# A cross-attention layer on one core: keys and queries prepared one batch further ahead, values through a second buffer

## What was changed

Projections of K and Q, so far made for the next batch, are made for the batch after it, and their tiles, the transposes and the values get new places over all sixteen steps. The values of the next batch are taken out of PSUM into a buffer of their own, `v_next`, and GpSimd copies them to `v_ones` when the batch before has finished with it. The bank of the value product is taken out after the third exponential of the step instead of after the fourth. GpSimd's and SyncE's lists are put in a new order, the statistics and the reciprocal of the sums are placed earlier, and the prologue prepares batch 1 up to its projections.

```diff
-    A_AT = {(0, 2): [("v", 0, 2), ("v", 0, 3)],
-            (1, 1): [("t_out", 1, "k", 0), ("t_out", 1, "k", 1)],
-            (1, 3): [("t_out", 1, "q", 0), ("t_out", 1, "q", 1)],
-            (3, 1): [("proj", 1, "k", 0)], (3, 3): [("proj", 1, "k", 1)],
-            (4, 2): [("proj", 1, "q", 0)], (5, 1): [("proj", 1, "q", 1)],
-            (5, 3): [("t_in", 2, "k", 0)], (6, 2): [("t_in", 2, "k", 1)],
-            (7, 1): [("t_in", 2, "q", 0)], (7, 3): [("t_in", 2, "q", 1)],
-            (13, 3): [("v", 1, 0)], (15, 3): [("v", 1, 1)]}
+    A_AT = {(1, 3): [("v", 1, 0)],
+            (2, 2): [("t_in", 2, "k", 0)], (3, 1): [("t_in", 2, "k", 1)],
+            (3, 3): [("t_in", 2, "q", 0)], (4, 2): [("t_in", 2, "q", 1)],
+            (5, 1): [("v", 1, 1)], (5, 3): [("v", 1, 2)],
+            (6, 2): [("t_out", 2, "k", 0)], (7, 1): [("t_out", 2, "k", 1)], (7, 3): [("v", 1, 3)],
+            (8, 2): [("t_out", 2, "q", 0)], (9, 1): [("t_out", 2, "q", 1)],
+            (12, 2): [("proj", 2, "k", 0)], (13, 3): [("proj", 2, "k", 1)],
+            (14, 2): [("proj", 2, "q", 0)], (15, 3): [("proj", 2, "q", 1)]}
...
+    A_START += [("t_in", 1, n, half) for n in "kq" for half in range(2)]
     A_START += [("proj", 0, n, t) for t in range(CT) for n in "kq"]
-    A_START += [("t_in", 1, n, half) for n in "kq" for half in range(2)]
-    A_START += [("v", 0, c) for c in range(2)]
+    A_START += [("v", 0, c) for c in range(KC)]
+    A_LEAD = {2: [("t_out", 1, "k", t) for t in range(CT)], 3: [("t_out", 1, "q", t) for t in range(CT)],
+              5: [("proj", 1, "k", t) for t in range(CT)], 6: [("proj", 1, "q", t) for t in range(CT)]}
...
+        v_next = sb("v_next", [P, KC, C])
...
# SyncE
-                def batch(b, first=False, last=False, load_more=True):
+                def batch(b, first=False, last=False, load_more=True, spill_more=True):
                     fill_stack(b, NG - 1)
                     if not first:
                         store_pv(b - 1, NG - 1)
-                    if not first:
                         load_ctx(b - 1)
-                    if not last:
-                        spill_q(b + 1)
-                    if not first:
                         spread_inverse(b - 1)
                     store_pv(b, 0)
                     if not last:
                         fill_stack(b + 1, 0)
+                    if load_more:
+                        load(b + 3, "k")
                     if not first:
                         load_q(b - 1)
-                    if load_more:
-                        load(b + 3, "k")
-                        load(b + 3, "q")
-                    store_pv(b, 1)
                     if not last:
                         fill_stack(b + 1, 1)
+                    store_pv(b, 1)
+                    if load_more:
+                        load(b + 3, "q")
+                    if spill_more:
+                        spill_q(b + 2)
+                    if not last:
                         fill_stack(b + 1, 2)
+                    store_pv(b, 2)
                     if not first:
                         store_r(b - 1)
-                    store_pv(b, 2)
...
# GpSimd
                 def ln_split(b, n):
-                    last_read = ("v", b - 1, KC - 1) if n == "k" else ("proj", b - 1, "q", CT - 1)
-                    wait_apart(pool, a_made, a_upto(*last_read))
+                    wait_apart(pool, a_made, a_upto("proj", b - 1, n, CT - 1))
+                    if n == "k":
+                        wait_apart(pool, a_made, a_upto("v", b - 1, KC - 1))
...
+                def place_v(b):
+                    for c in range(KC):
+                        if not zero(b):
+                            wait_apart(pool, pv_made, b * STEPS - KC + c + 1)
+                        wait_apart(pool, a_taken, a_upto("v", b, c))
+                        pool.tensor_copy(v_ones[:, c, :, 0:D],
+                                         v_next[:, c, :].rearrange("p (h d) -> p h d", d=D)).then_inc(v_copied, 1)
+
...
                 def batch(b, first=False, tokens_more=True, load_more=True):
-                    ln_split(b + 1, "k")
-                    ln_split(b + 1, "q")
+                    if not first:
+                        place_v(b)
                     kq_split(b + 1)
+                    if tokens_more:
+                        tokens(b + 2)
                     if first:
                         split_ffw_weights()
                     else:
                         ctx_split(b - 1)
                     if tokens_more:
-                        tokens(b + 2)
+                        ln_split(b + 2, "k")
+                        ln_split(b + 2, "q")
                     if load_more:
                         add_pos(b + 3, "k")
                         add_pos(b + 3, "q")
...
                 tokens(1)
+                place_v(0)
+                ln_split(1, "k")
+                ln_split(1, "q")
                 add_pos(2, "k")
...
# ScalarE
                 def take_v(b, c):
                     if not zero(b):
-                        act.wait_ge(pv_made, b * STEPS + c + 1 - KC)
+                        act.wait_ge(v_copied, (b - 1) * KC + c + 1)
                     act.wait_ge(a_made, a_upto("v", b, c))
-                    act.activation(v_ones[:, c, :, 0:D],
-                                   a_tile("v", b, c)[:, 0:C].rearrange("p (h d) -> p h d", d=D), ACT.Copy
-                                   ).then_inc(a_taken, 1)
+                    act.activation(v_next[:, c, :], a_tile("v", b, c)[:, 0:C], ACT.Copy).then_inc(a_taken, 1)
...
                             for kind, off, *rest in A_AT.get((s, j), ()):
                                 if off < left:
                                     TAKE[kind](b + off, *rest)
-                        if s % KC == 0 and s:
-                            take_pv(b, s // KC - 1)
-                        if s == 0 and not zero(b):
-                            take_pv(b - 1, NG - 1)
+                            if s % KC == 0 and j == context_after(s):
+                                if s:
+                                    take_pv(b, s // KC - 1)
+                                elif not zero(b):
+                                    take_pv(b - 1, NG - 1)
...
# VectorE
-                STATS = {(6, 2): (("k", 0), ("k", 1)), (7, 1): (("k", 2), ("k", 3)),
-                         (8, 2): (("q", 0), ("q", 1)), (9, 1): (("q", 2), ("q", 3))}
-                MEANS = {(7, 3): "k", (9, 3): "q"}
-                INVERT = (4, 2)
+                STATS = {(3, 1): (("k", 0), ("k", 1)), (3, 3): (("k", 2), ("k", 3)),
+                         (4, 2): (("q", 0), ("q", 1)), (5, 1): (("q", 2), ("q", 3))}
+                MEANS = {(4, 0): "k", (5, 3): "q"}
+                INVERT = (3, 1)
...
# TensorE
                     if g == 0:
-                        pe.wait_ge(a_taken, a_upto("v", b, c))
+                        pe.wait_ge(v_copied, b * KC + c + 1)
...
                 for q in range(LEAD):
                     for j in range(HG):
                         max_scores(0, q, j)
                         if (q, j) == (KC + 1, 1):
                             transpose_max(0, 0)
+                    for kind, b, *rest in A_LEAD.get(q, ()):
+                        MAKE_A[kind](b, *rest)
                 batch(0)
```

More of the change, by code:

```diff
@@ L89, in lead @@
         return (b, q) if q < STEPS else (b + 1, q - STEPS)
-    a_order = list(A_START)
+    a_order = A_START + [tile for q in range(LEAD) for tile in A_LEAD.get(q, ())]
     d_order = []
@@ L243, in xattn_kernel @@
         stacked = [sem(f"stacked{g}") for g in range(NG)]
+        v_copied = sem("v_copied")
         mx_hi = sem("mx_hi")
@@ L439, in _ @@
                              allow_slow_non_contiguous=True).then_inc(ffw_weights, DMA)
-                for g in range(NG - 1):
-                    fill_stack(0, g)
+                fill_stack(0, 0)
+                fill_stack(0, 1)
                 spill_q(0)
@@ L444, in _ @@
                 load(2, "q")
+                fill_stack(0, 2)
+                spill_q(1)
                 batch(0, first=True)
@@ L448, in _ @@
                 batch(B - 3, load_more=False)
-                batch(B - 2, load_more=False)
+                batch(B - 2, load_more=False, spill_more=False)
                 sp.wait_ge(r_stored, (B - 2) * DMA)
@@ L452, in _ @@
                 load_r(1, 1)
-                batch(B - 1, last=True, load_more=False)
+                batch(B - 1, last=True, load_more=False, spill_more=False)
                 load_r(2, 0)
@@ L591, in _ @@
                 batch(B - 2, tokens_more=False, load_more=False)
+                place_v(B - 1)
                 ctx_split(B - 2)
@@ L745, in _ @@
                     act.activation(w_split[n][:, 0], w_raw[n], ACT.Copy).then_inc(w_hi_done, 1)
-                for tile in A_START[4:]:
-                    kind, b, *rest = tile
+                for kind, b, *rest in A_START[4:]:
                     TAKE[kind](b, *rest)
```

(14 more changed lines are left out.)

## The program it belongs to

```python
q  = layer_norm(transpose(x + pos),   ln_q_g,  ln_q_b)     # (16, 512, 256)
kv = layer_norm(transpose(ctx + pos), ln_kv_g, ln_kv_b)
Q, K, V = split(q @ Wq), split(kv @ Wk), split(kv @ Wv)    # 16 heads of 16
attn = einsum('bhqd,bhkd->bhqk', Q, K) / sqrt(16)
y = merge(einsum('bhqk,bhkd->bhqd', softmax(attn), V)) @ Wo
r = y + q
h = layer_norm(r, ffn_ln_g, ffn_ln_b)
h = gelu(h @ W1 + b1) @ W2 + b2
return transpose(h + r)
```

## Where the time went without the edit

| | |
|---|---|
| median of 3 runs | 1366.53 us |
| the profiled execution, its own time | 1365.34 us |
| span of its trace | 1363.5 us |
| TensorE matmul busy | 1195.2 us (88%) |
| VectorE busy | 936.2 us (69%) |
| ScalarE busy | 847.0 us (62%) |
| GpSimd busy | 561.2 us (41%) |
| mean granted TensorE clock | 0.938 of full speed |
| chain that ended last: TensorE / DMA / ScalarE / SyncE's queue | 58% / 15% / 8% / 6% |

### One profiled run, no edit

The page is one execution under the profiler, slowest core; times in us unless marked ns, Lnnn a source line. Parts: engine busy times, 40 slices in busy tenths (PEclk is TensorE's granted clock), DMA queues, the critical chain, the costliest instruction groups (busy, mean ns, idle before and its releaser), DMA issues.

```text
span 1363.5 us, 26047 instructions
## 1 busy us (share of the span) xinstructions
PE 1195.2 (88%) x6656; PEld 646.0 (47%) x6656; DVE 936.2 (69%) x1870; ACT 847.0 (62%) x1574; POOL 561.2 (41%) x644
## 2 busy tenths in 40 slices
PE   4698888989888889888989898989897886999998
PEld 3343444444444444444444444444443334788887
DVE  6676777777777767777777777777776744566664
ACT  3175766666666756665757576756675765566764
POOL 4363627263636453645454535353623013122221
PEclk9598999999999989998989898989998997999999
DMA  4727474656555564656565646564655622222221
GB/s 139 140 42 116 97 150 127 108 134 102 140 98 145 92 151 83 148 87 149 86 152 84 154 80 152 85 153 80 124 97 109 117 80 73 86 69 92 77 77 62
DMA packets 75408, 147.76 MB, mean 108 GB/s; under 512 B 15984, under 2 KB 19568, under 8 KB 73328
## 3 DMA queue, kind: packets, MB, share of 16 engines
q1 hardware_dynamic: 70080, 145.27, 49.3%
q10 hardware_dynamic: 5296, 2.11, 0.6%
HBM read 53.49 MB, written 42.47 MB: 70 GB/s over the span
## 4 chain that ended last, share of the span: by engine, by line
PE 58%; DMA 15%; ACT 8%; SPq 6%; issue 6%; DVE 4%; ACTq 2%; POOL 0%; DVEq 0%; POOLq 0%
PE pv_ps L1058 14%; PE a_bank L1047 8%; PE a_bank L996 8%; DMA stacks<-m_both 6%; SPq L341 6%; DMA stacks<-parts 5%; PE d_bank L1037 5%; PE d_bank L1024 5%; ACT probs L655 4%; PE a_bank L1115 4%; PE pv_ps L1136 2%; PE a_bank L1004 2%; PE d_bank L1136 2%; ACT pv_sb L671 2%; PE a_bank L1120 2%
## 5 line engine op out<-in xcount | busy, mean ns | idle before, releaser
L779 DVE TENSOR_REDUCE neg_max<-d_bank 128x1 f32<-128x512 f32 x1024 | 651.9, 683 | 214.5 <-PE d_bank L1037 211.3
L655 ACT ACTIVATE probs<-a_bank 128x512 f32<-128x512 f32 x1024 | 552.5, 606 | 264.6 <-PE a_bank L1047 230.5
L1037 PE MATMUL d_bank<-stacks 48*128 48x512 f32 x1024 | 388.8, 481 | 54.7 <-DMA stacks<-parts 49.4
L1047 PE MATMUL a_bank<-stacks 50*128 50x512 f32 x1024 | 373.7, 456 | 17.4 <-DMA stacks<-m_both 15.0
L1058 PE MATMUL pv_ps<-probs,v_ones 128*32 128x512 f32 x2048 | 285.6, 631 | 57.0 <-ACT pv_sb L671 35.2
L1047 PEld LDWEIGHTS a_bank<-stacks 50*128 50x128 f32 x1024 | 171.9, 194 | 206.7 <-ACT probs L655 103.5
L1037 PEld LDWEIGHTS d_bank<-stacks 48*128 48x128 f32 x1024 | 173.1, 196 | 87.0 <-issue 48.2
L502 POOL CAST ln_parts_k<-ln_k 128x512 fp32r<-128x512 f32 x30 | 18.4, 614 | 288.9 <-ACT ln_k L630 235.2
L1058 PEld LDWEIGHTS pv_ps<-probs,v_ones 128*32 128x32 f32 x2048 | 41.5, 109 | 149.8 <-ACT probs L655 98.7
L714 ACT ACTIVATE stacks<-a_bank,b_col 128x512 fp32r<-128x512 f32 x64 | 44.2, 691 | 70.0 <-PE a_bank L1120 69.6
L1024 PE MATMUL d_bank<-ctx_parts,w_split_o 128*128 128x512 f32 x192 | 69.4, 510 | 9.6 <-POOL ctx_parts L534 9.6
(11 more groups left out here) (111 smaller groups left out, 1598.0 us busy)
## 6 DMA issues: line engine op xcount, KB each, us to landing
stacks<-parts SPq DMA_DIRECT2D x384, 128.0 KB, 4.6
ctx_scratch<-pv_sb SPq DMA_DIRECT2D x64, 256.0 KB
kv_in<-in_ctx_dram SPq DMA_DIRECT2D x16, 512.0 KB, 6.1
x_in<-in_x_dram SPq DMA_DIRECT2D x16, 512.0 KB, 8.0
q_scratch<-ln_q SPq DMA_DIRECT2D x16, 512.0 KB, 5.7
ctx_raw<-ctx_scratch SPq DMA_DIRECT2D x32, 256.0 KB
inv_sum<-inv_scratch SPq DMA_DIRECT2D x32, 256.0 KB
q_res<-q_scratch SPq DMA_DIRECT2D x16, 512.0 KB, 5.1
```

The source lines that it names most:

```text
L655: act.activation(probs[:, s % 2, j, :], a_tile("sc", b, s, j)[:, :], ACT.Exp, scale=SCALE).then_inc(a_taken, 1)
L779: dve.tensor_reduce(neg_max[:, g % 2, column(j ^ 1, c):column(j ^ 1, c) + 1], d_tile("mx", b, q, j)[:, :], AX_X, ALU.max, negate=True).the ...
L1037: pe.matmul(ps[:, :], q_rows[:, c * P:(c + 1) * P], k_rows, start=True, stop=True).then_inc(d_made, 1)
L1047: pe.matmul(ps[:, :], k_rows[:, c * P:(c + 1) * P], q_rows, start=True, stop=True).then_inc(a_made, 1)
```

## Expected

TensorE was taken to bound the batch loop. Gains of 2.7, 3 and 0.8 us less 1 leave 5.5 us in each of 14 batches, 77 us, less 7 for the prologue: 70 us, giving 1297 us, range 1268 to 1340.

## On the chip

Change in run time: +5.5%.

| | before | after |
|---|---|---|
| median | 1365.12 us (1358.98 to 1369.58, 4 runs) | 1444.49 us (1433.26 to 1450.68, 4 runs) |
| ratio | | 1.0552, 95% interval 1.0504 to 1.0599 (the two medians alone give 1.058) |
| span of the trace | 1363.5 us | 1442.1 us |
| mean granted TensorE clock | 0.938 | 0.911 |
| first and last request of the sums | 146.1 and 1137.9 us | 158.6 and 1216.0 us |

The change made the kernel 79 us slower. The last two rows of the table divide that: 12.5 us are lost before the first request of the sums, in the prologue and the first batch, 66 us (4.4 us each) in the 15 batches between the requests, and 0.5 us behind the last.

A forecast was written before the change was run, and what follows sets the result against it.

The forecast's parts named there:

- the strongest way to end slower: VectorE, blocked on the sums, stops the maxima some 3 us per batch, clock falls, longer prologue added: 1380 us; slower overall 0.08.
- about 1 us for the reciprocal: Cost per batch in the loop: the reciprocal moves more than a step ahead, so VectorE may wait for the sums.
- 2.7 us of wait: Once per batch, the maxima of the next batch's group 0 wait for their stack; all 2.7 us counted as gain.
- the fill can go right behind the store, some 5 us sooner: In SyncE's list, earlier projections finish the K and Q split early, so the stack's transfers go out 5 us sooner or more.
- 3 us of clock per batch: TensorE's granted clock in the loop: about 3 of the 4.4 us of full-speed work lost per batch counted as gain.
- 0.2 us for each context bank: Value product's wait for its bank: 0.2 us gained for each of four banks, 0.8 us per batch.
- 7 us for the longer prologue: Estimated cost, once, of preparing batch 1 in the prologue; taken off the 77 us gain.
- TensorE bounds the loop: Inside the batch loop TensorE is the limit, about 67.5 us per batch; VectorE and ScalarE have about 49 and 44 us.

## Review

### Why the prediction was wrong

Forecast were 1297 us, 5% faster; measured were 1444 us, 5.5% slower. The mechanism named as the strongest way to end slower came about; it had been given 1380 us, too low a price, and all ways to end slower together a chance of 0.08.

**The cause.** VectorE's list holds the reciprocal of the sums one step sooner, and the new table of tiles leaves TensorE two other tiles ahead of that place where it had six, so VectorE arrives there before the sums do. It waits 4.4 us in every batch, TensorE runs out of banks for the maxima and waits 3.3 us, and behind such a wait its granted clock was 0.51 for 10 us. With the reciprocal alone put back to its old place the kernel took 1385.4 us in place of 1444.5, so 59 of the 79 us hang on it. With the reciprocal early in the otherwise unchanged kernel before, the ratio was 1.0014 (0.9988 to 1.0040): the place costs only together with the rest of the change. This is the main cause, and shown. That it is the tiles' places, and not another part of the change, that make the early place costly is read from the traces and was not tested by itself.

**The step that failed: "about 1 us for the reciprocal".** The prediction had the two numbers, a request of the sums at 546.1 and a reciprocal at 552.6, but took the slack from the old order of the tiles. Counted from the first issue of a batch's last stack, VectorE was at the early place after 15.6 us in the kernel before with the reciprocal early, and after 13.4 us with the whole change, as TensorE has less to do ahead of it. The request of the sums came after 15.2 and 15.6 us. The last context bank was copied out 2.6 us sooner than before, but its store stood behind the six issues of the last stack and took 10.1 us until the request in place of 8.2, and the load took 2.2 us more. The wait was 4.4 us in place of about 1, TensorE stood 3.3 us of it, and the 10 us at a granted clock of 0.51 behind that brought back the half clock that the sum had counted as a gain.

**2.7 us of wait, as "the fill can go right behind the store, some 5 us sooner".** The fill did: counted in the same way, it went out at 25.3 us in place of 31.2. But it was held against TensorE's old arrival, the same error once more. With the reciprocal put back, TensorE reached the maxima that need the stack at 34.1 us in place of 38.1, and the six issues took 7.7 us in place of 5.7, so it waited for the stack 3.35 us per batch (33.5 us in ten), more than the 2.7 us of before. After the whole change this wait does not show, as TensorE then came later, held up at VectorE. Where the fill was issued between the two halves of the inverse's way out, with the reciprocal back and the maxima's cast made as a reduction, the wait vanished and the time fell from 1389.4 to 1354.7 us: K and Q no longer held the fill, the order of SyncE's list did.

**2.7 us of wait and 3 us of clock per batch, as a gain.** The waits were read rightly, but a wait that is taken away was counted in full, as if nothing else came next. In the kernel of 1354.7 us the mean clock of the loop was 0.97, against 0.94 before, yet a batch fell only from 66.1 to 65.0 us: 1.9 us per batch went into a new wait for the scaled context at the output projection. What took the rest is open.

**0.2 us for each context bank.** Nothing. The value product waited 3.5 us per batch before (24.8 us for the bank's copy and 12.0 us for exponentials from 200 to 900 us) and 3.5 us after (34.6 us for exponentials). ScalarE does the same two things between two value products, in the other order.

**7 us for the longer prologue.** Before the first request of the sums 12.5 us were lost. With the reciprocal back, moving the split of the feed-forward weights out of a long run of GpSimd brought that request from 157.4 to 146.6 us, half a microsecond off the 146.1 of before. So up to there the work moved into the prologue cost next to nothing on balance; most of the loss was one VectorE instruction that stood for 9.6 us beside GpSimd's run, and the half clock behind it. The whole kernel gained only some 5 us from this, within the intervals of the two ratios (1.0115, 1.0053 to 1.0178, and 1.0077, 1.0045 to 1.0109), so how much of the 1.15%, about 16 us, that the kernel with the reciprocal back still loses it accounts for is not settled.

What was right: TensorE bounds the loop, the fill went out as much sooner as forecast, and the sums were the place of danger.

### What to carry to other kernels

Before an instruction is moved ahead in an in-order list, take its operand's arrival from the chain that makes it, and the engine's own arrival from the new order of the work, not from the old trace: shorter steps ahead of it brought VectorE to the reciprocal 2.2 us sooner here and the sums no sooner, and TensorE 4 us sooner to a stack that landed 3.1 us sooner. A transfer whose data are ready early gains nothing while it stands in its queue behind something that waits; look at what precedes it in that list before counting its wait as saved. And when one wait is gone, count the gain only up to the next chain: here a wait of 1.9 us per batch at the output projection came up when the 2.7 us for the stack were gone.

### What the runs showed of the hardware

A small VectorE instruction can stand through several GpSimd instructions. A cast of 128x16 values took 0.17 us as a rule and 9.65 us beside an unbroken run of GpSimd, ending 0.03 us after it, although the longest single GpSimd instruction in that run took about 2.4 us. It is not always so: in the kernel with the last context bank stored ahead of the last stack and the reciprocal back, one such cast stood 9.44 us, to the end of GpSimd's run, and another earlier in the same run 0.63 us, to the end of one instruction (612.79 against 612.76), though the next one followed at once. What decides between the two is open. Made as a reduction, it never took over 0.172 us in 64 executions, and the subtraction behind it, with two operands in SBUF, stood 9.43 us in its place. The Trainium skill, "SBUF — State Buffer", section "Who interferes with whom", has both halves of this: copies and casts can contend with GpSimd for a shared pair of ports, an instruction with two SBUF inputs contends with a GpSimd instruction that reads SBUF, and on this chip a reduction never does. The trace agrees on which instructions stand. In the same section of the Trainium skill whoever issues first gets the pair for the whole instruction; here the wait lasted through a whole run of instructions in some places and through one in others, and the measurement decides.

The six issues of one stack's fill took 5.08 us at 579.05 and 8.20 us at 604.65 in the same batch of the changed kernel. What stretched the second was not tried.
